# The closing phase of a four-layer graph kernel: normalisation as matrix products, and where its sums and transposes are put

## What was changed

Per graph, `y * scale + shift` times the mask becomes products into PSUM: one of the mask (repeated eight times over the partitions and turned) with the shift of each tile, and eight of `y` turned with a diagonal of the scale. `y` is masked before it is stored; the last graph's `y` stays in SBUF. TensorE transposes the seven loaded graphs and ScalarE copies them out while the last graph is normalised; products that nobody reads (`fill`) stand between. Sums of the first seven graphs are taken while TensorE runs the last layer. Centring goes to ScalarE in 16 slices a graph, the inverse square root to GpSimd as a power, without correction step.

```diff
@@ sync @@
-            sp.wait_ge(y_out, 16 * (B + 2))
+            sp.wait_ge(y_out, 16 * (B + 1))
             sp.wait_ge(at_used, B * T + T)
-            for b in range(B):
+            for b in range(B - 1):
                 sp.dma_start(yf[:, b * NC_:(b + 1) * NC_], y_all[b]).then_inc(fy_in[b], 16)
@@ tensor @@
+            def turn_y(b):
...
+                src = graph(yf, b) if b < B - 1 else y
+                for k in range(HALF):
+                    h, a = divmod(k, TQ)
+                    mm = nc.tensor.transpose(side[:, b % 2, h, a * P:(a + 1) * P], src[:, k * P:(k + 1) * P], ident[:, :])
+                mm.then_inc(y_turned, 1)
+            def affine(b):
+                pe.wait_ge(y_t_made, b + 1)
+                if b >= 2:
+                    pe.wait_ge(z_step, 2 * (b - 2) + 1)
+                for h in range(2):
+                    nc.tensor.matmul(z_bank(b, h), mask_t[:, b * P:(b + 1) * P], shift_t[:, h * W:(h + 1) * W],
+                                     start=True, stop=False)
+                    for k in range(TQ):
+                        a = b * NC_ + h * W + k * P
+                        mm = nc.tensor.matmul(z_bank(b, h)[:, k * P:(k + 1) * P], yt[:, a:a + P], scale_d,
+                                              start=False, stop=(k == TQ - 1))
+                mm.then_inc(z_mm, 1)
...
+            turn_y(0)
+            pe.wait_ge(y_bias, B * 2 + OPEN)
+            for b in range(1, B - 1):
+                fill(acc[:, Q - 1, :], 3, xs_flat)
+                turn_y(b)
...
             nc.tensor.matmul(acc[:, 0, 0:C + 1], all_ones[:, :], ht[:, 0:C + 1], start=True, stop=True).then_inc(sums_mm, 1)
+            fill(acc[:, Q - 1, :], 8, xs_flat)
+            turn_y(B - 1)
+            fill(acc[:, Q - 1, :], 22, xs_flat)
             pe.wait_ge(sums_ready, 2)
             nc.tensor.matmul(acc[:, 1, 0:C], all_ones[:, :], ht[:, 2 * C:3 * C], start=True, stop=True).then_inc(sums_mm, 1)
+            fill(acc[:, Q - 1, :], 22, xs_flat)
+            pe.wait_ge(z_weights, 2)
+            pe.wait_ge(y_t_made, B)
+            for b in range(B):
+                affine(b)
+                fill(side[:, 0, 0, :], 4, xs_flat)
@@ scalar @@
-                act.wait_ge(y_done, b * 2 + 2)
+                act.wait_ge(y_kept, b + 1)
                 act.dma_start(y_all[bass.ds(b, 1), :, :].rearrange("a p n -> p (a n)"), y[:, :]).then_inc(y_out, 16)
...
+            nc.scalar.activation(mask_t, acc[:, 0:KP, :].rearrange("p h w -> p (h w)"), ACT.Copy).then_inc(mask_t_made, 1)
+            for b in range(B - 1):
+                y_transposed(b)
             stats(B - 1)
+            y_transposed(B - 1)
...
             def z_squares(b):
+                act.wait_ge(z_mean, b + 1)
+                for t in range(T):
+                    xt = graph_tiles(xf, b)[:, t, :]
+                    ins = nc.scalar.activation(xt, xt, ACT.Identity, bias=z_column(Z_MEAN, b, t, 1))
+                ins.then_inc(z_centred, 1)
                 act.wait_ge(z_centred, b + 1)
-                nc.scalar.activation(sqf[:, b * NC_:(b + 1) * NC_], xf[:, b * NC_:(b + 1) * NC_], ACT.Square)\
-                  .then_inc(z_sq, 1)
+                nc.scalar.activation(graph(yt, b), graph(xf, b), ACT.Square).then_inc(z_sq, 1)
@@ vector @@
+            dve.wait_ge(l2_used, B * T + OPEN_L2)
+            rounding_rest(early)
+            link(nc.vector.tensor_reduce(ht[:, 8 * C:9 * C], of(y_sum[:, :], early).rearrange("p (b c) -> p c b", c=C),
+                                         AX.X, ALU.add))
...
+            nc.vector.tensor_tensor(ht[:, 0:C], ht[:, 8 * C:9 * C], of(y_sum[:, :], last), ALU.add).then_inc(sums_ready, 1)
+            rounding_rest(last)
...
+            nc.vector.tensor_tensor(scale_d.rearrange("p (t c) -> p t c", c=C), ident[:, :].rearrange("p (t c) -> p t c", c=C),
+                                    over_tiles(scale, 2, C), ALU.mult).then_inc(z_weights, 1)
+            nc.vector.tensor_tensor(shift_t.rearrange("p (t c) -> p t c", c=C), tile_of.unsqueeze(2).broadcast_to([P, T, C]),
+                                    over_tiles(shift, T, C), ALU.mult)\
+              .then_inc(z_weights, 1)
 
             def z_residual(b):
...
-                dve.wait_ge(z_masked, b + 1)
-                nc.vector.scalar_tensor_tensor(graph(xf, b), graph(yf, b), 0.0, graph(xf, b), ALU.max, ALU.add)\
-                  .then_inc(z_step, 1)
+                dve.wait_ge(z_mm, b + 1)
+                nc.vector.scalar_tensor_tensor(graph(xf, b), acc[:, b % 2 * KP:b % 2 * KP + KP, :].rearrange("p h w -> p (h w)"),
+                                               0.0, graph(xf, b), ALU.max, ALU.add).then_inc(z_step, 1)
...
+            for b in range(2):
+                z_residual(b)
+            for b in range(B + 1):
+                if b + 2 < B:
+                    z_residual(b + 2)
                 if b < B:
+                    z_deviation(b)
+                if b >= 1:
+                    z_finish(b - 1)
@@ gpsimd @@
                 nc.gpsimd.tensor_tensor(sq_tiles, y_tiles, over_tiles(y_mean, T, C), ALU.add).then_inc(y_diff, 1)
+                nc.gpsimd.tensor_tensor(y_tiles, y_tiles, spread_mask(b), ALU.mult).then_inc(y_kept, 1)
...
+            for b in range(B):
+                pool.wait_ge(z_var, 2 * b + 2)
+                nc.gpsimd.tensor_tensor(z_column(Z_RSTD, b), z_column(Z_VAR, b), half_neg[:, 0:1].broadcast_to([P, T]), ALU.pow)\
+                  .then_inc(z_rstd, 1)
```

More of the change, by code:

```diff
@@ L62, in sems @@
             return [sem(f"{name}{i}") for i in range(n)]
-        y_all = nc.dram_tensor("y_all", (B, P, NC_), F32).ap()
+        y_all = nc.dram_tensor("y_all", (B - 1, P, NC_), F32).ap()
         x3_all = nc.dram_tensor("x3_all", (B, P, NC_), F32).ap()
@@ L191, in build @@
         y_done = sem("y_done")
+        y_kept = sem("y_kept")
         y_out = sem("y_out")
         x3_out = sem("x3_out")
-        fy_in = sems("fy_in", B)
+        fy_in = sems("fy_in", B - 1)
         fx_in = sems("fx_in", B)
@@ L200, in build @@
         var_root = sem("var_root")
[L201 to L204, removed]
+        mask_repeated = sem("mask_repeated")
+        mask_turned = sem("mask_turned")
+        mask_t_made = sem("mask_t_made")
+        y_turned = sem("y_turned")
+        y_t_made = sem("y_t_made")
+        z_weights = sem("z_weights")
+        z_mm = sem("z_mm")
         z_step = sem("z_step")
@@ L209, in build @@
         z_var = sem("z_var")
-        z_inverse = sem("z_inverse")
-        z_root = sem("z_root")
-        z_newton = sem("z_newton")
+        z_rstd = sem("z_rstd")
         z_out = sem("z_out")
@@ L292, in build, with graph, graph_tiles, z_column @@
         U_STEPS = W0_STEP + 3 * 4 + 3
-        MEANS, INVERSE, ROOT, NEWTON = [9 * C + k * 2 * T for k in range(4)]
+        Z_MEAN, Z_VAR, Z_RSTD = [9 * C + k * B * T for k in range(3)]
+        yf = at[:, 0, 0:8, :].rearrange("p a n -> p (a n)").bitcast(F32)
+        xf = at[:, 0, 8:16, :].rearrange("p a n -> p (a n)").bitcast(F32)
+        yt = at[:, 1, 0:8, :].rearrange("p a n -> p (a n)").bitcast(F32)
+        REPEAT = P // T
+        mask_t = at[:, 1, 10, :].bitcast(F32)
+        shift_t = at[:, 1, 11, :].bitcast(F32)
+        scale_d = at[:, 1, 12, 0:2 * P].bitcast(F32)
+        mask_r = at[:, 1, 13, :].bitcast(F32)
+        tile_of = at[:, 1, 14, 0:2 * T].bitcast(F32)
+        def graph(ap, b):
+            return ap[:, b * NC_:(b + 1) * NC_]
+        def graph_tiles(ap, b):
+            return graph(ap, b).rearrange("p (t c) -> p t c", c=C)
+        def z_column(k, b, t=0, n=T):
+            return ht[:, k + b * T + t:k + b * T + t + n]
+        def z_bank(b, h):
+            return acc[:, b % 2 * KP + h, :]
         OPEN = 1
@@ L390, in _ @@
                     l2_load(b, i)
-            yf = at[:, 0, 0:8, :].rearrange("p a n -> p (a n)").bitcast(F32)
-            xf = at[:, 0, 8:16, :].rearrange("p a n -> p (a n)").bitcast(F32)
-            sp.wait_ge(y_out, 16 * (B + 2))
+            sp.wait_ge(y_out, 16 * (B + 1))
             sp.wait_ge(x3_out, 16 * (B + 1))
             sp.wait_ge(at_used, B * T + T)
-            for b in range(B):
+            for b in range(B - 1):
                 sp.dma_start(yf[:, b * NC_:(b + 1) * NC_], y_all[b]).then_inc(fy_in[b], 16)
@@ L564, in add_x, with fill @@
                                              xs[:, t, part_ * C:(part_ + 1) * C], ident16[:, :], start=False, stop=False)
-            def fill(home, count):
+            def fill(home, count, src=at[:, 0, 0, 0:W]):
                 for n in range(count):
-                    nc.tensor.matmul(acc[:, home, :], ident16[:, :], at[:, 0, 0, 0:W], start=True, stop=True)
+                    nc.tensor.matmul(home, ident16[:, :], src, start=True, stop=True)
             def layer_3(b):
@@ L641, in layers_0_to_2 @@
                 project_halves(0, b, fold)
-                fill(0, 10)
+                fill(acc[:, 0, :], 10)
                 if type(b) is int and b == 0:
```

(133 more changed lines are left out.)

## The computation

```python
y = matmul(adj, x) + x
y = matmul(y, weight) + bias
y = y / maximum(norm(y, axis=2), 1e-12)
m, cnt = mask[..., None], sum(mask)
mean = sum(y * m, axis=(0, 1)) / cnt
var = sum((y - mean) ** 2 * m, axis=(0, 1)) / cnt
y = relu(((y - mean) / sqrt(var + 1e-5) * gamma + beta) * m)
x = layernorm(x + y)
```

## Baseline

| What | Value |
|---|---|
| median of three runs | 2447.7 us |
| profiled execution, its time and its span | 2446.84 us, 2445.0 us |
| last large products and projection end | about 2327.7 us |
| last graph's normalisation and sums, to the shift of the batch norm | to 2354.8 us |
| loop over eight graphs, then the last store | 2354.8 to 2445.0 us |
| VectorE and GpSimd busy in 2355 to 2388 us | 28.28 and 31.44 us of 33 |
| granted TensorE clock in 2338 to 2355 us, and after | 0.50, 0.50 |
| load of `y` and `x3` back, 2338 to 2355 us | 395 GB/s |
| twelve filling products of 512 columns at 2293.35 us | 2.76 us |
| square of a graph on ScalarE, 128x1024 | 1.06 us |
| `y` times mask on GpSimd, 128x1024 | 1.90 us |
| in the loop's last round: GpSimd done with `y`; ScalarE issues its store | 2180.7 us; 2188.48 us |

### One profiled run, no edit

One profiled execution on the slowest core, in us unless ns is written; L12 is line 12 of the kernel. 1 busy time (PEld: TensorE's weight loads), 2 busy tenths in 40 slices (PEclk: granted clock), 3 DMA queues, 4 the chain that ended last, 5 costly groups with the idle time before them and its releaser, 6 DMA issues.

```text
span 2445.0 us, 41563 instructions
## 1 busy us (share of the span) xinstructions
PE 2148.4 (88%) x12690; PEld 998.7 (41%) x12788; DVE 1298.6 (53%) x2629; ACT 947.7 (39%) x1959; POOL 609.0 (25%) x596
## 2 busy tenths in 40 slices
PE   4889899998999989998999989999899989999800
PEld 2344344443445434453445434454344534454300
DVE  7940288314972179511982149721795119821179
ACT  5830177103751058311771037510583117710111
POOL 2510044101540034200441014400342004410055
PEclk9999999999999999999999999999999999999955
DMA  8920788028951489117880289414891178802431
GB/s 237 322 82 18 258 275 277 27 74 278 302 173 44 163 280 312 55 43 271 275 263 27 86 276 303 163 44 174 268 307 61 43 265 278 266 27 79 154 146 69
DMA packets 338026, 431.58 MB, mean 177 GB/s; under 512 B 17267, under 2 KB 280437, under 8 KB 323445
## 3 DMA queue, kind: packets, MB, share of 16 engines
q1 hardware_dynamic: 335200, 420.31, 51.9%
q10 hardware_dynamic: 2708, 9.44, 1.2%
HBM read 417.11 MB, written 12.58 MB: 176 GB/s over the span
## 4 chain that ended last, share of the span: by engine, by line
PE 73%; DVE 9%; DMA 8%; issue 5%; ACT 2%; POOL 1%; SPq 0%; ACTq 0%; DVEq 0%; POOLq 0%
PE acc L525 14%; PE side L417 9%; PE acc L480 9%; PE acc L482 9%; PE acc L481 9%; PE acc L428 8%; PE acc L543 7%; DMA pair<-adj 4%; DMA col_ring<-adj 3%; PE side L420 2%; PE side L470 2%; DVE at L941 1%; PE side L450 1%; PE side L435 1%; ACT gate L727 1%
## 5 line engine op out<-in xcount | busy, mean ns | idle before, releaser
L1340 POOL TENSOR_TENSOR pair<-pair,gate 128x512 f32<-128x512 f32 x256 | 326.2, 1274 | 650.4 <-DVE pair L940 622.6
L525 PE MATMUL acc<-at,xs 128*64 128x512 f16 x3072 | 396.6, 399 | 41.9 <-DVE xs L1049 34.7
L417 PE MATMUL side<-ident,col_ring 128*128 128x128 f32 x2048 | 338.9, 289 | 89.5 <-DVE at L941 39.5
L480 PE MATMUL acc<-at,pair 128*128 128x512 f16 (+1 forms) x1024 | 388.3, 379 | 0.0
L481 PE MATMUL acc<-at,pair 128*128 128x512 f16 (+1 forms) x1024 | 388.1, 379 | 0.0
L482 PE MATMUL acc<-at,pair 128*128 128x512 f16 (+1 forms) x1024 | 388.1, 379 | 0.0
L724 ACT ACTIVATE at<-side 128x512 f32 (+1 forms) x512 | 306.0, 598 | 195.3 <-PE side L417 168.0
L417 PEld LDWEIGHTS side<-ident,col_ring 128*128 128x128 f32 x2048 | 218.1, 142 | 378.5 <-issue 196.0
L941 DVE TENSOR_TENSOR at<-side,at 128x512 f32 (+1 forms) x512 | 349.4, 682 | 0.0
L727 ACT ACTIVATE gate<-side 128x512 f32<-128x512 f32 x512 | 305.0, 596 | 0.1
L428 PE MATMUL acc<-pair,v 128*64 128x512 f32 x1024 | 273.5, 618 | 12.3 <-POOL v L1353 6.2
(11 more groups left out here) (156 smaller groups left out, 2068.8 us busy)
## 6 DMA issues: line engine op xcount, KB each, us to landing
col_ring<-adj SPq DMA_DIRECT2D x512, 256.0 KB, 5.0
row_ring<-adj SPq DMA_DIRECT2D x128, 512.0 KB, 5.6
ht<-adj SPq DMA_DIRECT2D x128, 512.0 KB, 5.6
pair<-adj SPq DMA_DIRECT2D x56, 1024.0 KB, 6.6
row_ring<-adj SPq DMA_DIRECT2D x24, 1024.0 KB, 6.1
col_ring<-adj SPq DMA_DIRECT2D x16, 1024.0 KB, 6.8
ht<-adj SPq DMA_DIRECT2D x16, 1024.0 KB, 6.1
xs<-adj SPq DMA_DIRECT2D x16, 512.0 KB, 4.9
```

The source lines that it names most:

```text
L417: mm = nc.tensor.transpose(turn[:, q % 2, t * P:(t + 1) * P], col_ring[:, q, t, :], ident[:, :])
L480: nc.tensor.matmul(out_c, hi, at_q(0, j, c), start=start, stop=False)
L525: mm = nc.tensor.matmul(acc[g * C:(g + 1) * C, home, :], xs[:, i, part_ * C:(part_ + 1) * C], at[:, h, i, c:c + W], start=(first and n == ...
L1340: nc.gpsimd.tensor_tensor(k, k, gate[:, 0, :], ALU.mult).then_inc(k_done[q], 1)
```

## Expected

The prediction took VectorE's chain in the closing loop, waiting on or slowed beside GpSimd, as the bound. Saving 38 us less 6 for fill and drain, 2447.7 - 32 gave about 2416 us, between 2407 and 2430.

## Timing with the edit

Faster: a run takes 1.5% less time than it did.

The changed kernel takes 2406.89 us (median of four runs, 2399.49 to 2417.4) beside 2446.98 us of the kernel before on the same chip (2445.07 to 2449.11). The ratio is 0.9854, 95% interval 0.9825 to 0.9884: faster by 28 to 43 us. The profiled execution took 2399.49 us, with a span of 2397.7 us.

The account below looks back on a forecast made before the run.

Parts of the forecast that it names:

- The pace of the loop: Closing loop over eight graphs: near 5.5 us a graph instead of 10.87, with VectorE 5.4, ScalarE 5.3, TensorE 4.3.
- The saving of the loop: Closing loop: 5.4 us saved in each of about seven steps, some 38 us, less 6 us for fill and drain.
- The fill: Start of the closing loop's new pipeline: slower, sharing 6 us with the drain; TensorE needs 4.3 us a graph.
- The price of the other products: TensorE in the closing loop: 2048 float32 columns a graph, read as about 3.4 us from 0.53 a half-width pair.
- The drain: End of the closing loop's new pipeline: slower, within the 6 us charged for fill and drain together.
- The statistics: Ahead of the closing loop: about unchanged; first product queues behind six turned graphs, ends near 2342; shift moves little from 2354.56.
- the mask pass that the change adds: Within the graph loop: ends before ScalarE reaches the store, so given nothing.
- The way to lose: Closing stretch: half clock delays first sum some 13 us, 0.6 us centring slices restore old pace; about 2461 us; slower 0.03.

## Looking back

### Why the prediction was right

**The cause.** The closing loop over eight graphs was set by passes on VectorE and GpSimd that wait for and slow each other. The change takes the affine step (scale, shift and mask of `y`) from both and gives it to TensorE, which was idle there (0.00 us busy in 2355 to 2440), and so cuts the steady pace from 10.87 to 5.06 us a graph. The closing stretch, from the last graph's bias pass (the step behind its last projection) to the end of the span, falls from 117.3 to 83.9 us. With the affine step's part alone (and the layer norm as before) it fell to 90.4 us, with the layer norm's part alone to 108.2 us: the affine step carries most of it. It does so less by VectorE's scale pass, 1.1 us a graph, than by two VectorE steps that no longer begin beside GpSimd's shift and mask passes and end behind them: together they lost 3.3 us a graph. The forecast named both, the passes taken off and those slowed beside GpSimd; its mechanism was right.

**The pace of the loop.** Forecast near 5.5 us, from four long passes of VectorE at 1.22 us and some short steps; measured 5.06 us, with VectorE busy 19.59 us of 20. The estimate of 5.4 us for VectorE was 0.3 too long. ScalarE was forecast at 5.3 us a graph, on 0.26 us for each centring slice; sixteen took 3.93 us (0.245 each from start to start) and the square 1.06 us. So ScalarE is as full as VectorE (19.87 us of 20). The forecast let VectorE alone set the pace; the rows show that ScalarE sets the length of the loop at least as much. It runs without a gap from the first graph's mean to its last square, 39.4 us, and VectorE's next step for that graph begins 0.29 us later. Without the unread products (`fill`) the residual passes (which add the positive part of `y` to `x3`) came sooner one behind the other, yet the time from the first of them to the last square was the same 42.1 us. What relieving one of the two alone would bring was not run.

**The saving of the loop.** Forecast 38 us over seven steps, less 6 for filling and draining the new pipeline. Measured: 35.3 us between the first and the last residual pass, 1.0 ahead of the first, less 2.8 behind the last, 33.4 in all. The forecast took the old pace of 10.87 us for each of the seven steps, though they averaged 9.80 (the first took 6.1 us, with no second reduction and no finishing pass yet, the last 6.7, with no scale, shift and mask left; two in the middle took over 12), and charged more for the new pipeline's ends than they cost: the seven new steps averaged 4.76 us, and the ends cost 1.8 us in all, not 6. The two errors cancel, and that the sum came out so close is luck.

**What fills and drains it.** The fill was named rightly: TensorE's 4.37 us a graph (4.3 forecast) paced the first three steps, with VectorE idle 1.7 us ahead of the first two passes that followed and 0.35 ahead of the next; 0.86 us of the 4.37 are the four unread products. The price of the other products, 3.4 us, does not follow from the rows that the forecast names for it: 0.53 us for a half-width pair of 512 columns gives 2.1 us for 2048, and how 3.4 comes of that is not said. The products took 3.5 us (full-width ones 0.86 for each 512 columns). The term came out, but not by those rows. The drain wasn't put in figures by cause. Its last links are ScalarE's last square, which ends at 2388.53, a reduction and a small step to 2390.23, and one power on GpSimd from 2390.50 to 2393.36, which the last finishing pass waits for. The three last powers stand in a row of 9.52 us, but the last of them began only 0.27 us after its input was there: what stands open is one power of 2.9 us.

**The statistics.** They were forecast to stay, with the first sum's product held back behind six turned graphs to about 14 us after the bias pass; it ran at 12.0 us (11.8 before). The batch norm's shift was computed 27.0 us after the bias pass, 26.9 before. It was not the turned graphs that kept it there: the product had ended by 12.4 us after the bias pass and was first read at 15.1 (14.9 before), as two 128x64 passes of VectorE ahead of that read took 2.28 and 1.83 us, where one just ahead of them took 0.22. GpSimd's passes over `y` ran at that time, and they ended together. Taking seven graphs' sums early made those passes small, but the wait for GpSimd took the time back. The second of the GpSimd passes is the mask pass that the change adds. The forecast gave it nothing, because in the loop over graphs it ends before the store; behind the last graph it is not free: put alone into the kernel before, it made the closing stretch 1.6 us longer.

**The way to lose.** It needed TensorE at half clock and centring slices of 0.6 us. The granted clock was 1.00 while there were products, and a slice cost 0.245 us. Even without the unread products the clock fell only for the first half graph, and the closing stretch grew by 2.5 us.

**The whole time.** The forecast of a 32 us gain stands beside 33.4 us in the closing stretch of the profiles. The forecast time was 2416 us, between 2407 and 2430; the median of 2406.89 us stands at the very edge of that, and the ratio on the 2447.7 us of the forecast gives 2412. The medians differ by 40 us, and the 6.7 us beyond the closing stretch are not shown to be the change's: executions of the kernel before spread over 17 us, in the six kernels' profiles the bias pass starts anywhere from 2313.81 to 2332.23 us, and the interval of the ratio (28 to 43 us) holds both figures.

### What to carry to other kernels

In a loop whose stages run on several engines, count each engine's time for one round and look for the idle one: passes moved from two engines that disturb each other to an idle third can be worth more than their own length (here 4.2 us a graph, of which the scale pass taken from VectorE was 1.1). Count again for the engine that takes the work: here ScalarE, given the centring, became as full as VectorE. Then look at the ends: a long small operation that hides in the steady state stands open in the last round. And measure such a change between two marks inside the trace, since the whole time here spread by more than its smaller parts were worth.

### What the hardware showed that was not expected

A VectorE pass with two inputs from SBUF that began during a GpSimd pass over 1024 values a partition ended only behind it. In the changed kernel the 128x64 pass that began at 2324.75 ended at 2327.03, 0.07 us after the GpSimd pass of 2324.53 to 2326.96, and the next one ended at 2328.90, 0.08 us after the GpSimd pass that ended at 2328.82. A long pass ended later: in the kernel before, the finishing pass of 128x1024 that began at 2409.63 ended at 2412.44, 1.08 us after the GpSimd pass of 2409.43 to 2411.36. Where the VectorE pass began first it was GpSimd's that grew: the scale pass at 2404.08 kept its 1.22 us, and the centring pass that began at 2404.24 took 2.81 us in place of 1.90. The Trainium skill, on the page "SBUF — State Buffer", section "SBUF: two separate sides", says that a VectorE pass with two SBUF inputs and a GpSimd pass that reads SBUF share one port pair by an exclusive lock, which the one that starts first holds for its whole instruction. These rows agree with that. The power on GpSimd does not: with the layer norm's half alone, a VectorE residual pass with two SBUF inputs began 0.53 us into the power of 2392.82 to 2395.72 and kept its 1.22 us.

Passes with one input differ among themselves. With the layer norm as before and the affine step on TensorE, GpSimd's centring pass ran from 2396.88 to 2398.78: VectorE's reduction of 128x1024 beside it (2396.71 to 2397.92) took 1.21 us as ever, while the 128x16 scale step behind that took 0.85 us in place of 0.17 and ended at 2398.80, with the GpSimd pass.

The power on GpSimd costs far more than its size: 3.46 us on average for 128x16 values here (2.9 us, or 3.8 where a finishing pass of VectorE was under way as it began), where a square root of the same size took ScalarE 0.20 us before the change.
